# Four modulated convolution layers composed into one nine-tap convolution per sample

**Profiler page.** One profiled execution on the slowest core, in us unless ns is written; L12 is line 12 of the kernel. 1 busy time (PEld: TensorE's weight loads), 2 busy tenths in 40 slices (PEclk: granted clock), 3 DMA queues, 4 the chain that ended last, 5 costly groups with the idle time before them and its releaser, 6 DMA issues.

```text
span 378.6 us, 6181 instructions
## 1 busy us (share of the span) xinstructions
PE 346.8 (92%) x2400; PEld 225.7 (60%) x2400; DVE 294.9 (78%) x504; ACT 141.3 (37%) x322; POOL 133.7 (35%) x153
## 2 busy tenths in 40 slices
PE   4999879999999999998697698999989999999996
PEld 3234629873696748967496235338479854375673
DVE  4778997168786999599999999999997735567461
ACT  1337570156953018300103025877440063550500
POOL 5322672808019630478005607232364000033000
PEclk9879998999999999999899699999999999999999
DMA  7838210000000001000300001028110011000001
GB/s 223 336 108 301 89 45 13 0 2 0 2 2 0 30 0 58 2 2 2 104 28 2 1 28 57 0 64 321 70 57 29 2 56 57 1 28 29 28 29 55
DMA packets 15581, 21.39 MB, mean 56 GB/s; under 512 B 2112, under 2 KB 10304, under 8 KB 15040
## 3 DMA queue, kind: packets, MB, share of 16 engines
q1 hardware_dynamic: 15264, 17.39, 13.7%
q10 hardware_dynamic: 288, 3.61, 2.4%
HBM read 16.79 MB, written 4.19 MB: 55 GB/s over the span
## 4 chain that ended last, share of the span: by engine, by line
PE 54%; DVE 31%; ACT 5%; DMA 4%; issue 3%; POOL 1%; SPq 1%; POOLq 0%; ACTq 0%; DVEq 0%
PE acc L576 18%; PE acc L541 6%; PE acc L495 6%; DVE pblk L1133 5%; PE acc L557 3%; PE acc L476 3%; DMA lbT<-in_lora_bT 3%; PE acc L479 2%; ACT z1b L710 2%; DVE S L1120 2%; PE acc L608 2%; PE acc L659 2%; PE acc L509 2%; DVE taps L968 2%; PE acc L635 2%
## 5 line engine op out<-in xcount | busy, mean ns | idle before, releaser
L816 POOL TENSOR_TENSOR km<-kT,const 128x1024 f32<-128x1024 f32 x32 | 63.0, 1970 | 77.3 <-DVE kT L1092 59.4
L710 ACT ACTIVATE z<-acc,tabB,tabA 128x128 f32<-128x128 f32 x176 | 64.8, 459 | 45.0 <-PE acc L495 23.1
L1133 DVE STREAM_TRANSPOSE pblk<-S 32x512 f32<-32x512 f32 x64 | 45.0, 703 | 1.2
L860 POOL TENSOR_TENSOR z<-z,edge 32x4 f32<-32x4 f32 x16 | 5.2, 324 | 110.3 <-DVE z L1048 56.3
L710 ACT ACTIVATE z1b<-acc,tabB,tabA 128x128 f32<-128x128 f32 x64 | 23.3, 476 | 54.7 <-PE acc L479 54.7
L576 PE MATMUL acc<-cH,wH 128*128 128x256 f32 x128 | 38.0, 297 | 5.8 <-DVE cL L1070 5.8
L541 PE MATMUL acc<-t,z 128*128 128x128 f32 x256 | 39.2, 276 | 0.1
L576 PE MATMUL acc<-cH,wL 128*128 128x256 f32 x128 | 37.6, 294 | 0.0
L576 PE MATMUL acc<-cL,wH 128*128 128x256 f32 x128 | 37.5, 293 | 0.0
L635 PE MATMUL acc<-woT,oT 128*128 128x512 f32 x64 | 31.9, 645 | 6.1 <-ACT oT L774 6.1
L541 PEld LDWEIGHTS acc<-t,z 128*128 128x128 f32 x256 | 34.3, 192 | 4.0 <-issue 3.6
(11 more groups left out here) (144 smaller groups left out, 727.4 us busy)
## 6 DMA issues: line engine op xcount, KB each, us to landing
wqkvT<-in_w_qkvT ACTq DMA_DIRECT2D x1, 3072.0 KB, 10.1
xp<-in_xph SPq DMA_DIRECT2D x8, 256.0 KB, 4.6
xres<-in_x SPq DMA_DIRECT2D x8, 256.0 KB, 4.9
scratch<-xs SPq DMA_DIRECT2D x8, 256.0 KB, 2.0
xp<-scratch SPq DMA_DIRECT2D x32, 64.0 KB, 2.1
out<-xs SPq DMA_DIRECT2D x8, 256.0 KB, 2.0
woT<-in_w_outT SPq DMA_DIRECT2D x1, 1024.0 KB, 7.4
kff<-in_ffn_w SPq DMA_DIRECT2D x1, 1024.0 KB, 4.9
```

The costliest lines, as they stand in the source:

```text
L710: last = nc.scalar.activation(dst[:, b, pad:pad + M], a[:, M * b:M * b + M], ACT.Identity, bias=tabB[:, layer, at:at + 1], scale=tabA[:, l ...
L816: tt(km[:, t], kT[:, t, g % 2, :].unsqueeze(1).broadcast_to((128, 8, 128)), mask, ALU.mult).then_inc(km_ready[t], 1)
L1133: last = v.transpose(pblk[q, r2, :, 32 * b:32 * b + 32], S[q, g % 2, 512 * r2:512 * r2 + 512].rearrange("p (h k) -> p h k", k=C))
```

**Old kernel.**

| | before |
|---|---|
| time, median of 3 | 381.02 us (379.2 to 382.26) |
| span of the profiled execution | 378.6 us |
| PE busy | 346.8 us (92%), 2400 instructions |
| PEld busy | 225.7 us (60%) |
| DVE busy | 294.9 us (78%), 504 instructions |
| ACT busy | 141.3 us (37%) |
| POOL busy | 133.7 us (35%) |
| chain that ended last | PE 54%, DVE 31%, ACT 5%, DMA 4% |

**Computes.**

```python
def layer(x, style, w, b, mw, mb, typ):      # w: 32 x 32 x 3
    s = style @ mw.T + mb                    # per sample and input channel
    weight = SCALE * w * s[:, None, :, None]
    demod = rsqrt(sum(weight * weight, axis=(2, 3)) + EPS)
    weight = weight * demod[:, :, None, None]
    if typ == 'same':        out = conv(x, weight, pad 1) + b
    elif typ == 'upsample':  out = blur(conv_transpose(x, weight, stride 2) + b, 2 * [1, 3, 3, 1] / 8, pad 1)
    elif typ == 'downsample': out = conv(blur(x, [1, 3, 3, 1] / 8, pad 2), weight, stride 2) + b
    return out

def cond(x, style, ...):                     # types: same, upsample, same, downsample
    for i in range(4): x = layer(x, style, ...)
    return x

x = x + attention(cond(x, ...))              # 32 heads of 16; the 32 channels are the tokens, 512 features
x = x + ffn(cond2(x, ...))                   # 512 x 512 matrix plus gated and shared low-rank updates
```

**Modification.** All four layers are linear in x, apart from the biases and the ends of the row. For every sample the kernel now composes the four weights into one kernel of 32 x 32 x 9 taps (`ker`): VectorE blurs the taps of the up and down layers and TensorE multiplies layer 4's kernel by layer 3's (ZA), by layer 2's (ZB) and by layer 1's (ZC, two halves), with the style scales applied as each result is read out of PSUM. The convolution of half the samples (CV, CW, CX: three taps each, 16 samples) is 144 products of 32 x 32 weights by 512 positions, on a 4 x 4 grid of tiles of the array. Three positions at each end of a row, and one inner position for the bias, are computed layer by layer for all samples at once (E0 to E4) and copied in by GpSimd. The result has samples on partitions, so TensorE transposes the tokens (TR) before the high and low split. The low-rank weights (LO) are computed at the start and kept in DRAM until the feed-forward part. Queries and keys are computed for four groups at once (K, Q). The softmax, the masked keys on GpSimd and the block writes by VectorE (`v.transpose` into `pblk`) are as before.

```diff
-        order = of(0, "PA.0 PB.0 L1.0 PC.0 L2.0 L2.1 L1.2 L3.0 L2.2 L2.3 L4.0 L4.1 L3.2") + of(1, "PA.0")
...
+        order = of(0, "PA.0 PB.0") + of(1, "PA.0") + of(0, "ZA.0 LO.0 ZB.0 LO.1 E0.0 E1.0 ZC.0 ZC.1 E2.0 LO.2 E3.0 LO.3")
+        order += of(0, "CV.0 CW.0 CX.0 E4.0") + of(1, "PB.0") + of(0, "CU.0 CU.1 WS.0 CV.1 CW.1 CX.1") + of(1, "ZA.0")
+        order += of(0, "CU.2 CU.3 VC.0 TR.0 TR.1 TR.2 TR.3 XB.0") + of(1, "ZB.0") + of(0, "K.0 KM.0") + of(1, "ZC.0 ZC.1")
+        order += of(0, "Q.0 SC.0 EX.0 V.0 TR.4 V.1 TR.5 KM.1 V.2 TR.6 V.3 TR.7 PC.0 NM.0 SC.1 EX.1 PV.0 KM.2 OUT.0 SC.2 "
+                       "NM.1 EX.2 PV.1 KM.3 OUT.1 SC.3 NM.2 EX.3 PV.2 OUT.2 K.1 KM.4 NM.3 PV.3 OUT.3 Q.1")
+        order += of(1, "E0.0 E1.0") + of(0, "V.4 SC.4 EX.4") + of(1, "E2.0") + of(0, "V.5 KM.5") + of(1, "E3.0") + of(0, "SC.5 NM.4 EX.5")
+        order += of(0, "V.6") + of(1, "E4.0") + of(0, "V.7 KM.6") + of(1, "CV.0 CW.0 CX.0 CU.0 KS.0") + of(0, "PV.4 OUT.4 SC.6 NM.5 EX.6")
+        order += of(1, "TR.0 TR.1 CU.1") + of(0, "PV.5 KM.7 OUT.5 SC.7 NM.6 EX.7") + of(1, "AX.0 TR.2 TR.3 Y.0")
+        order += of(0, "PV.6 OUT.6") + of(1, "Y.1") + of(0, "NM.7") + of(1, "AX.1") + of(0, "PV.7 OUT.7")
+        order += of(1, "Y.2 Y.3 E0.1 CV.1 E1.1 CW.1 E2.1 CX.1 E3.1 E4.1 CU.2 TR.4 TR.5 CU.3 AX.2 Y.4 TR.6 TR.7 Y.5 AX.3 Y.6 Y.7")
...
-            def layer4(step, c, g):
-                a = take(pe, step)
-                for tile in range(2):
-                    pe.wait_ge(halo_ready[tile], nth(c, g))
-                for b in range(GB):
-                    o = a[:, 128 * b:128 * b + 128]
-                    for i, z in enumerate((z3[:, 0, g % 2, b, 1:1 + M], z3[:, 1, g % 2, b, 1:1 + M], halo[:, g % 2, b, :])):
-                        last = mm(o, z, t4[:, i].rearrange("p a b -> p (a b)"), start=i == 0, stop=i == 2)
-                last.then_inc(acc_ready, 1)
...
+            def up(step, c):
+                a = [take(pe, step, p).rearrange("p (i n o) -> p i n o", i=2, o=C) for p in range(4)]
+                for e in range(2):
+                    pe.wait_ge(y2_ready[e], 2 * c + 2)
+                for s in range(6):
+                    at = (3, 2, 2, 1, 1, 0)[s]
+                    n0 = 2 * at + s - 5
+                    for p in range(4):
+                        for k in range(4):
+                            last = mm(a[p][32 * k:32 * k + 32, :, at:at + 4, :], slots[c][32 * p:32 * p + 32, T_UPA + s, :],
+                                      y2[32 * p:32 * p + 32, 2 * k:2 * k + 2, n0:n0 + 7:2, :], start=s == 0, stop=s == 5,
+                                      tile_position=(32 * p, 32 * k), skip_group_check=True)
+                last.then_inc(acc_ready, 4)
...
+            def convolve(step, c, h, taps):
...
+                for t in taps:
+                    for q in range(4):
+                        for p in range(4):
+                            rows_ = slice(32 * p, 32 * p + 32)
+                            src = xin[h][rows_, q, t:t + L] if c == 0 else xres[rows_, 4 * h + q, t:t + L]
+                            last = mm(a[p][32 * q:32 * q + 32, :], ker[c][rows_, 4 * h + q, C * t:C * t + C], src,
+                                      start=t == 0, stop=t == REACH - 1, tile_position=(32 * p, 32 * q), skip_group_check=True)
...
+            def turn_tokens(step, c, t):
...
+                for s in range(PH):
+                    last = nc.tensor.transpose(a[:, 128 * s:128 * s + 128], chain_out(c, t)[:, 128 * s:128 * s + 128], eye)
...
+                elif kind == "OUT":
+                    sp.wait_ge(added, g + 1)
+                    h, r = g // 4, g % 4
+                    for q in range(4):
+                        sp.dma_start(x2[h][32 * r:32 * r + 32, q, :],
+                                     xres[32 * q:32 * q + 32, g, PAD:PAD + L]).then_inc(x2_in[h], 16)
```

More of the change, by code:

```diff
@@ L42 @@
 BLUR = [0.125, 0.375, 0.375, 0.125]
-BLUR_EDGE = 0.125
 QK_SCALE = 1.0 / float(np.sqrt(HD))
+REACH, PAD, EDGE = 9, 4, 3
+PX = L + 2 * PAD
+N1, N2 = 7, 8
+L_ORDER = (1, 2, 3, 0)
 C_ALIBI, C_MASK = 0, HEADS * C
 C_SEL = C_MASK + 8
[L49 to L57, removed]
+C_EYE = C_SEL + C
+N_CONST = C_EYE + 128
+T_UPA, T_UPF, T_DN, T_FIRST, T_THIRD, T_ALL = 0, 6, 12, 18, 21, 24
+N_T = T_FIRST * C
+W_F, W_RAW = 0, 2 * TAPS * C
+W_1A = W_RAW + 9 * C
+W_3A = W_1A + TAPS * C
+W_D = W_3A + TAPS * C
+W_CB = W_D + NL * C
+N_W = W_CB + NL
+CHW = 8 * (-(-(N_T + N_W) // 8))
+S_T, S_MB = NL * PH * C, NL * PH * C + 2 * B
+N_S = S_MB + NL
+CHS = 8 * (-(-N_S // 8))
+S1, S2, S3, S0, A1, A0, A2, D4, B0, B1, E1, B2, B3 = range(13)
+N_TAB = 13
 def shape_constants():
@@ L240, in build @@
[L240 to L246 removed]
+        eye = const[:, C_EYE:N_CONST]
+        bqk = sb("bqk", [128, 2 * NT])
+        stat = sb("stat", [128, 2, 2, HEADS])
+        bv_row = sb("bv_row", [128, L])
@@ new lines, in build @@
+        ch_at = region("ch", 4 * L)
+        cl_at = region("cl", 4 * L)
+        cb_at = region("cb", 2 * L)
+        wo_at = region("wo", NT * L)
+        qt_at = region("qt", 4 * L)
+        kt_at = region("kt", 4 * L)
+        s_at = region("s", 2 * HEADS * C)
+        km_at = region("kmr", 8 * L)
+        v_at = region("v", 4 * 2 * L + 32)
+        pb_at = region("pb", 8 * L)
+        ot_at = region("ot", 2 * L)
+        cH, cL = sb_at("cH", ch_at, 0, [128, PH, 4, 128], F32R), sb_at("cL", cl_at, 0, [128, PH, 4, 128], F32R)
@@ new lines, in build, with weights @@
+        ker = [sb_at("ker0", km_at, 0, [128, G, REACH * C]), ker1]
+        end = [sb_at("end0", pb_at, 4 * PX, [128, T_ALL - T_UPF, 128]), end1]
+        chw = [sb_at(f"chw{c}", v_at, c * CHW, [128, N_T + N_W]) for c in range(2)]
+        slots = [z[:, 0:T_ALL * C].rearrange("p (s o) -> p s o", o=C) for z in chw]
+        def weights(c, at, n):
+            return chw[c][:, N_T + at:N_T + at + n]
+        e_at = 2 * CHW
+        e_in0 = sb_at("e_in0", v_at, e_at, [128, G, 2, 7])
+        e1_at = region("ends", 4 * 66)
@@ new lines, in build @@
+        ends_steps = ("E1", "E2", "E3", "E4")
+        first_use, fills, n, full, ends_full = {}, {}, 0, 0, 0
+        for step in order:
+            kind, c, g = step
+            if kind in banks_of:
+                first_use[step] = n
+                n += banks_of[kind]
+            if kind in ends_steps:
+                fills[step] = (ends_ready, ends_full)
+                ends_full += 1
+            elif kind == "CX":
+                fills["CV", c, g] = (acc_ready, full)
+                full += 4
+            elif kind in banks_of and kind != "CV":
+                fills[step] = (acc_ready, full)
+                full += banks_of[kind]
@@ L336, in acts_copies, with done, of_chain, nth @@
-        def acts_copies(c, g):
-            return sum(copied_by_act(*divmod(n, G)) for n in range(nth(c, g)))
-        def readers(step):
+        def done(eng, step):
+            ready, before = fills[step]
+            eng.wait_ge(ready, before + banks_of[step[0]])
+        def of_chain(c, h):
+            return c + h if c else 0
+        def nth(c, t):
+            return 8 * c + t + 1
+        def emptied_by(step):
             kind, c, g = step
+            if kind in ends_steps:
+                return [[(e_done, 4 * of_chain(c, g) + int(kind[1]))]]
@@ new lines, in emptied_by @@
+                "K": lambda: [[(k_ready, 4 * g + t + 1)] for t in range(NT)],
+                "Q": lambda: [[(q_ready, 4 * g + t + 1)] for t in range(NT)],
+                "V": lambda: [[(v_ready, g + 1)]],
+                "SC": lambda: [[(scored, 2 * g + 1)], [(scored, 2 * g + 2)]],
+                "PV": lambda: [[(oT_ready, g + 1)]],
+                "OUT": lambda: [[(added, g + 1)]],
+                "AX": lambda: [[(ax_ready, g + 1)]],
+                "Y": lambda: [[(y_ready, g + 1)]],
@@ new lines, in first_same @@
+            def first_same(step, c, i):
+                a = [take(pe, step, k) for k in range(4)]
+                for e in range(2):
+                    pe.wait_ge(y1_ready[e], 2 * c + 2)
+                first = weights(c, W_1A, TAPS * C)
+                for t in range(TAPS):
+                    for k in range(4):
+                        for p in range(4):
+                            last = mm(a[k][32 * p:32 * p + 32, C * t:C * t + N1 * C], first[32 * k:32 * k + 32, C * t:C * t + C],
+                                      y1[32 * k:32 * k + 32, i, p, :], start=t == 0, stop=t == TAPS - 1,
+                                      tile_position=(32 * k, 32 * p), skip_group_check=True)
+                last.then_inc(acc_ready, 4)
@@ new lines, in convolve, with ends @@
+                if taps[-1] == REACH - 1:
+                    last.then_inc(acc_ready, 4)
+            def ends(step, c, h):
+                kind = step[0]
+                n_ = 4 if c else G
+                before = of_chain(c, h)
+                a = take(pe, step)
+                if kind == "E1":
+                    pe.wait_ge(end_ready, c + 1)
```

(117 more changed lines are left out.)

1258 lines of the change are left out of this document (546 added, 712 removed).

**Predicted.** It counted TensorE's work most, with VectorE at 215 us no longer binding on average. TensorE's 346.8 us fell by 38 to about 309; idle of 32, plus 10 and minus 10, gave span 340, time 342 us, range 314 to 378.

**Effect.** The edit cost 10.9% of the run time.

The changed kernel takes 422.19 us (median of 4 runs, 420.48 to 422.93) beside 381.13 us for the kernel before (379.2 to 382.26). The ratio is 1.1095, with a 95% interval of 1.1045 to 1.1144: it is slower by 41 us.

What follows compares the result with a forecast made beforehand.

Steps and rivals of the forecast that it cites:

- the work of TensorE: TensorE's busy time over the whole kernel falls by 126.5 - 88 = 38 us, from 346.8 to about 309.
- The added terms: New TensorE work, 88 us: nine-tap products and composing 62 together, turning the tokens 14, end columns 12.
- nine-tap products: In the composed convolution, 1152 entries on 32x32 tiles at the values product's 29 ns each, put at 34 us.
- composing: Multiplying the four layers' weights into one kernel: 960 entries on 32x32 tiles at 29 ns, put at 28 us.
- turning the tokens: TensorE's transposes of the convolution's result: 64 products at layer 4's 0.22 us, 14 us.
- the end columns: Row ends computed layer by layer: some 54 products in three passes, 12 us.
- The removed term: TensorE's four layers go: 13.8 + 27.5 + 42.3 + 42.9 = 126.5 us.
- the work of VectorE: VectorE loses scalings, copies and half the splits but keeps 45.0 us of block writes: 294.9 falls to 215 us.
- the idle time: TensorE's idle time was 32 us; about 10 more from the start and some 10 back from fewer VectorE waits.
- The step that failed: TensorE's idle-time step: 32 us before, about 10 added by the start, some 10 back from fewer VectorE waits.
- the start: Styles, demodulation and three compositions in series add about 10 us of idle beyond what low-rank products fill.
- The way to slower that was named: 32x32 tiles run only four abreast, 115 ns an entry: convolutions 133 us, not 34; time about 465; slower 0.18.

**Why the prediction was wrong.**

The forecast was 342 us, with a range of 314 to 378, and the kernel took 422.19 us, slower than the 381.13 us before it.

**The main cause.** With the four layers gone, and queries, keys and values computed for four groups ahead, the list of steps leaves TensorE and VectorE taking turns in attention. TensorE issues a group's scores behind the output product of two groups before, that product stands behind the values product, and that waits for VectorE's softmax blocks; VectorE gets its next scores only when all of this is done. In the profile TensorE waits 57.9 us for the softmax blocks and VectorE 57.2 us for the output products, and in one group 24.0 us pass from scores to scores. Moving the attention steps alone, with the scores issued ahead of the values product, brought 422.19 down to 372.66 us: 49.5 us, more than the whole loss of 41. The attention stage fell from 243.1 to 194.2 us and the stretches before and behind it moved by at most 0.4 us.

**Right in sum, partly by luck: the work of TensorE.** The forecast put TensorE's busy time at 309 us after; it is 302.6. The added terms came out: nine-tap products were put at 34 us by the values product's pace of 29 ns an entry, and the four halves take 43 us (20.2 + 12.9 + 9.8); composing was put at 28 us and takes 24.6; turning the tokens at 14 and takes 9.9 (4.4 + 3.1 + 2.4); the end columns at 12 and take 14.9. All added terms together are 92 us, forecast 88. The removed term was too small: the layers were put at 126.5 us and took some 153 us in the kernel before, above all because layer 1's edge products, 15.2 us, had been left out. What hid this is that the output and values products, which the change leaves alone, took 73.2 us in place of 48.1. Two errors of about 25 us cancel; with the attention steps reordered TensorE is busy for 285.3 us, well under the 309.

**Right: the work of VectorE.** It was put at 215 us and is 193.6, where it was 294.9.

**Wrong: the idle time.** The step that failed reads: idle time was 32 us, a longer start adds about 10, "and fewer waits for VectorE give some 10 back". Idle time is 117.8 us. The step took an engine that is busy half the time for one that nobody waits for. In the kernel before TensorE had other work while VectorE ran a softmax: from one group's scores to its values product it was busy for 29.8 of 30.1 us, 8 us of that with the layers' products and 14.7 us with query, key and value products. The change removed the first and moved the second out of the way; in the same group after TensorE is busy for 11.5 of 33.1 us. How much of the loss goes with which of the two, no run separates. So TensorE waited 1.9 us for the blocks before, with VectorE busy 78% of the span, and 57.9 us after, with VectorE busy 46%. Leaving out half of VectorE's block writes, 22.6 us of work, took 26.6 us off the time. The question to ask of `order` was what TensorE has to do between a group's scores and its values product, and the list printed in the diff answers it: for groups 1 and 2 the values and output products of the group before and the next scores, and nothing else. The Trainium skill, Perfetto Trace Analysis, section "Optimization Strategy", says that where the most-contended engine changes over time, interleaving the regimes can help besides improving each one; the trace agrees from the other side: the change took out what had been interleaved, and the gaps appeared.

**Partly right: the start.** About 10 us were allowed for a longer serial start. TensorE is idle for 36.5 us up to the first scores product, where it was 10.1. Of these, 10.3 us are one stall, in which VectorE computes the second chain's style tables ahead of reading out a bank that TensorE needs. Moving the tables behind that read-out in the list brought 422.19 down to 412.62 us. The 10 us that were allowed are found elsewhere: TensorE waits 15.2 us for the style inputs to arrive, where it waited 4.8; what made these transfers later was not tried.

**Not seen: the clock.** Every price was taken at the pace of a TensorE that is kept busy. In the attention stage the mean granted clock is 0.80, and output products that took 3.67 us right behind a convolution, at 1.00, took 5.3 to 6.6 us behind waits, at 0.55 to 0.69 (0.50 is 1.2 GHz and 1.00 is 2.4 GHz). With TensorE kept at work by products that are thrown away, the output products fell from 45.0 to 28.9 us in all and the time to 411.05 us. So 11 us of the loss go with the clock, as a consequence of the waits: the reordering of attention, which took the waits for the blocks away, brought the output products to 29.3 us by itself. The Trainium skill, TensorE: Matmul & The Clock Gate, section "Loop structure matters more than you think", says that the loop nest decides whether matmuls stay at the high clock; here the order of the steps did.

**The way to slower that was named** was that 32x32 tiles run only four abreast, for 465 us. That did not happen: the 1152 entries took 43 us, 37 ns each, and not 115. The kernel became slower by another way, which was not among those weighed; the chance of 0.18 for slower was given for the wrong reason.

The change itself was not a bad trade: with the attention steps reordered and the tables moved, the kernel with the composed convolution takes 361.61 us, 0.9515 of the kernel before (0.9417 to 0.9613). That kernel is not at its limit either: TensorE is busy 284.0 of its 359.4 us. What it waits for in those 75 us was not tried, nor whether the kernel before would gain from the same reordering; it waited only 1.9 us for the blocks.

**What to carry to other kernels.**

Work that is taken off one engine may have been what covered its waits for another: before a saving is counted, follow each engine's own order of steps around the change and ask what it will do in that time afterwards. Two engines of which neither is busy all the time, with waits for one another that are about equal in sum (57.9 and 57.2 us here), are likely to be taking turns; here the remedy was to issue the next scores, on which VectorE starts, ahead of the values product, for which TensorE waits. The waits cost a second time here, 11 us through TensorE's clock.

**What the runs showed of the hardware.**

Sixteen tiles of 32x32 ran side by side: 34 ns an entry of 512 columns in the best half (37 over all four), where a full-size entry of the same columns took 430 ns (1.72 us for four), 12.6 times as fast. The Trainium skill, TensorE: Matmul & The Clock Gate, section "Measured speedup vs the span model", has 10.6 times for this packing; the ratio here comes out higher, for float32 products of two entries each.

Filling part of a wait was worth nothing here: five extra products that ended 6.2 us ahead left the values product at a granted clock of 0.50 and the time unchanged, and products fitted to the wait gave 11 us.

VectorE's subtraction of the row maximum takes 1.23 us in one group and 2.89 us in another, with the same shapes. In two windows of the kernel after, the longer one has GpSimd busy with the masked keys for all of it, the shorter one has GpSimd idle (the fifth pair after the length):

```profile
173.88:176.77 2.89, 0.00 (x0) 0.00 (x0) 2.89 (x2) 0.00 (x0) 2.89 (x2) 0.75 0.08 20
197.86:199.09 1.23, 0.00 (x0) 0.00 (x0) 1.23 (x2) 0.00 (x0) 0.00 (x0) 1.00 0.15 35
```

The Trainium skill, SBUF — State Buffer, section "🔬 SBUF: two separate sides", says that VectorE and GpSimd share a pair of ports, that whichever starts first holds it for its whole instruction, and that VectorE operations with two inputs in SBUF, as this one, take it against a GpSimd operation that reads SBUF. The two windows agree with it; no run here took GpSimd's work away to show it. The eight subtractions took 10.1 us in the kernel before and 17.6 after; how much of these 7.5 us is in the loss of 41 was not tried either.
